# Gated cross-attention and expert layer on one core: three context tiles loaded two slots ahead, written-out loops, logits copied by ScalarE, heads times norm weight on GpSimd

### Which function is being tuned?

```python
# first layer; q = layernorm(x), k = v = ctx, per batch and head
gin = concatenate([q, k, v])
ig, fg = gin @ w_igate.T + b_igate, gin @ w_fgate.T + b_fgate
log_D = cumsum differences of log_sigmoid(fg) + ig, masked to s >= t
C = (q k^T / sqrt(128)) * exp(log_D - rowmax(log_D))
h = (C / (max(|C.sum|, exp(-rowmax)) + eps)) v
x = x + tanh(g_xattn) * (layernorm per head of h) * (1 + ln_weight)
# second layer; xf = layernorm(x)
gates = softmax(xf @ Wg.T); top 2 of 8 experts, 1075 places each
y = gelu(rows @ W1[e] + b1[e]) @ W2[e] + b2[e]
x = x + tanh(g_ffn) * (weighted sum of a row's two results)
```

### What does the change do?

Four edits, all in stage one:

1. `CTX_BUFS = 3`: three context tiles with a semaphore each. Slot b loads the context of batch b+2 instead of b+1, behind the same wait. Batch 0's context is loaded in slot -2, ahead of the constants; batch 1's behind the constants and ahead of the padding rows.
2. The loops on all engines are written out, a batch is a plain number, and the register waits with the extra semaphore increments behind them (`wait_apart`, `passed`) are gone.
3. `copy_logits` moves from VectorE to ScalarE, in a slot behind the copy of the first turned queries of `ahead`, and twice in the tail.
4. The product of the heads with `gvec` moves from VectorE to GpSimd (`weigh_heads`), for batches 0 to 6; batch 7 keeps it on VectorE. VectorE's addition takes its two operands in the other order.

```diff
+CTX_BUFS = 3
-        vs = [sb(f"vs{p}", [P, ST, NH, VW], F32, a_mem) for p in range(2)]
+        vs = [sb(f"vs{p}", [P, ST, NH, VW], F32, a_mem) for p in range(CTX_BUFS)]
...
             def load_ctx(b):
-                p = b[1] % 2
-                wait_apart(sp, head_summed, at(b, 4, -4))
+                p = b % CTX_BUFS
+                wait_past(sp, head_summed, at(b, 4, 4 - 4 * CTX_BUFS))
...
             def slot(b):
                 when(b, spread_maxima)
                 when(ahead, load_front)
-                when(front, load_ctx)
+                if ahead != 1:
+                    when(ahead, load_ctx)
...
             sp.dma_start(gvec[:, :], ln_w.partition_broadcast(P)).then_inc(const_in, 16)
+            load_ctx(1)
             sp.dma_start(xn_dram[TOK:TOK + P, :], zeros[:, :]).then_inc(xn_stored, 16)
...
-            for b in range(-1, 2):
-                slot((0, b))
-            with sp.Fori(0, (B - 4) // 2) as i:
-                slot((i, 2))
-                slot((i, 3))
-            for b in range(B - 2, B):
-                slot((0, b))
+            for b in range(-1, B):
+                slot(b)
...
+            def weigh_heads(b, half):
+                pool.wait_ge(heads_normed, at(b, 2, half + 1))
+                hs = heads[b % 2]
+                for t in range(half * ST // 2, (half + 1) * ST // 2):
+                    ins = G.tensor_tensor(hs[:, t, :, 0:DH], hs[:, t, :, 0:DH], gvec[:, :].rearrange("p (h c) -> p h c", h=NH), ALU.mult)
+                ins.then_inc(heads_weighed, 1)
+
             def slot(b):
-                if there(b):
-                    for h in range(NH):
-                        mask(b, h)
+                mask(b, 0)
+                mask(b, 1)
+                when(b - 1, weigh_heads, 0)
+                mask(b, 2)
+                when(b - 1, weigh_heads, 1)
+                mask(b, 3)
+
+            pool.wait_ge(consts_ready, 1)
...
+            def copy_logits(b):
+                act.wait_ge(logits_made, START + at(b, 1, 1))
+                A.copy(logits[:, 4 * b:4 * b + ST, :], logit_ps).then_inc(logits_copied, 1)
...
                 when(b, copy_head, 2)
                 when(ahead, copy_front, 0)
+                when(last, copy_logits)
                 when(b, copy_head, 3)
...
-            lows(4, 7)
+            lows(4, 5)
+            copy_logits(LAST_BATCH - 1)
+            lows(5, 7)
...
             copy_router(LAST_BATCH)
+            copy_logits(LAST_BATCH)
             lows(8, 14)
...
             def residual(b, half, chain):
-                if not (in_slot(b, B - 1) and half == 0):
-                    dve.wait_ge(heads_normed, at(b, 2, half + 1))
-                for t in tiles:
-                    ins = V.tensor_tensor(hs[:, t, :, 0:DH], hs[:, t, :, 0:DH], gvec[:, :].rearrange("p (h c) -> p h c", h=NH), ALU.mult)
-                chain(ins)
+                if b < B - 1:
+                    dve.wait_ge(heads_weighed, at(b, 2, half + 1))
+                else:
+                    if half == 1:
+                        dve.wait_ge(heads_normed, at(b, 2, half + 1))
+                    for t in tiles:
+                        ins = V.tensor_tensor(hs[:, t, :, 0:DH], hs[:, t, :, 0:DH], gvec[:, :].rearrange("p (h c) -> p h c", h=NH), ALU.mult)
+                    chain(ins)
                 for t in tiles:
-                    ins = V.tensor_tensor(mine, mine, hs[:, t, :, 0:DH], ALU.add)
+                    ins = V.tensor_tensor(mine, hs[:, t, :, 0:DH], mine, ALU.add)
...
                 when(back, second_stats, chain)
-                when(last, copy_logits)
                 when(front, gate_tops)
```

More of the change, by code:

```diff
@@ L327, in build @@
                     PS[:, SCORE + 1, S - P:S]]
[L331 to L332 removed]
         def at(b, each, more):
[L337 removed]
+            return b * each + more
         def at_own(b, each, more):
[L341 to L348, removed]
+            return b // 2 * each + more
+        LAST_BATCH = B - 1
         TABLE, RANKS = 0, (0, 6, 7)
@@ L488, in slot @@
+                sp.dma_start(xn_rows[b], xn[:, :, :]).then_inc(xn_stored, 16)
             def slot(b):
-                ahead, front, back, last = near(b, 2), near(b, 1), near(b, -1), near(b, -2)
+                ahead, front, back, last = b + 2, b + 1, b - 1, b - 2
                 when(b, spread_maxima)
                 when(ahead, load_front)
-                when(front, load_ctx)
+                if ahead != 1:
+                    when(ahead, load_ctx)
                 when(last, store_x1)
@@ L615, in _ @@
             G.memset(wrouter[:, :, :], 0.0)
-            for p in range(2):
+            for p in range(CTX_BUFS):
                 G.memset(vs[p][:, :, :, DH:VW], 1.0)
@@ L897, in slot @@
             def slot(b):
-                ahead, front, last = near(b, 2), near(b, 1), near(b, -2)
+                ahead, front, last = b + 2, b + 1, b - 2
                 spread = not there(b)
@@ L937, in slot @@
                 when(ahead, turn_front, 2)
-            slot((0, -2))
+            slot(-2)
             pe.wait_ge(consts_ready, 1)
-            for b in range(-1, 2):
-                slot((0, b))
-            with pe.Fori(0, (B - 4) // 2) as i:
-                slot((i, 2))
-                slot((i, 3))
-            for b in range(B - 2, B + 2):
-                slot((0, b))
+            for b in range(-1, B + 2):
+                slot(b)
             tables(6, 12)
@@ L1126, in slot @@
             def slot(b, chain):
-                ahead, front, back, last = near(b, 2), near(b, 1), near(b, -1), near(b, -2)
+                ahead, front, back, last = b + 2, b + 1, b - 1, b - 2
                 when(b, exponentials, 0)
-                if in_slot(b, B - 1):
+                if b == B - 1:
                     lows(0, 2)
@@ L1653, in _ @@
             dve.wait_ge(consts_ready, 1)
-            for b in range(-1, 2):
-                slot((0, b), link)
-            with dve.Fori(0, (B - 4) // 2) as i:
-                chain = Chain(dve, v_chain, i, 2 * V_SLOT)
-                slot((i, 2), chain)
-                slot((i, 3), chain)
-                chain.closed()
-            for b in range(B - 2, B):
-                slot((0, b), link)
+            for b in range(-1, B):
+                slot(b, link)
             head_stats(LAST_BATCH, LAST_STATS)
```

204 lines of the change are left out of this document (87 added, 117 removed).

### What did one profiled run look like?

How to read it: one execution, slowest core, us unless ns; L and a number is a source line. 1 busy time by engine, 2 the same in 40 slices (tenths; PEclk the granted TensorE clock), 3 DMA queues, 4 the chain that set the end, 5 groups by cost and what they waited for, 6 DMA issues and landing times.

```text
span 1920.3 us, 30355 instructions
## 1 busy us (share of the span) xinstructions
PE 1811.7 (94%) x11068; PEld 1570.8 (82%) x11068; DVE 1279.8 (67%) x2890; ACT 1101.8 (57%) x2022; POOL 686.1 (36%) x506
## 2 busy tenths in 40 slices
PE   4988987689999999999999999999999999999997
PEld 3766765578888888888888888888888888888886
DVE  4589888786667665766576657665766576657651
ACT  3567766665556555655555556555655555565542
POOL 0000110235443544354335443534353335333333
PEclk9999997689999999999999999999999999999999
DMA  5256353516554655465546555656555555555544
GB/s 173 88 173 223 131 176 118 151 30 132 100 111 92 121 101 112 90 122 96 116 89 118 102 112 96 117 97 116 94 114 98 115 101 110 98 111 91 96 74 58
DMA packets 177773, 214.36 MB, mean 112 GB/s; under 512 B 20464, under 2 KB 102512, under 8 KB 176608
## 3 DMA queue, kind: packets, MB, share of 16 engines
q0 software_dynamic: 50176, 90.77, 32.1%
q1 hardware_dynamic: 127456, 121.74, 20.2%
HBM read 123.10 MB, written 89.34 MB: 111 GB/s over the span
## 4 chain that ended last, share of the span: by engine, by line
PE 86%; DVE 5%; DMA 3%; ACT 3%; issue 1%; SPq 1%; POOL 0%; POOLq 0%; DVEq 0%; ACTq 0%
PE PS L1004 41%; PE PS L982 34%; PE PS L826 3%; DMA vs<-in_ctx_dram 2%; PE PS L817 2%; PE PS L960 2%; PE PS L765 1%; SPq L457 1%; PE PS L845 1%; PE PS L779 1%; DVE x_lo L1758 1%; DVE stats L1404 1%; ACT one_lo L1180 0%; DVE x_back L1517 0%; DVE h_lo L1765 0%
## 5 line engine op out<-in xcount | busy, mean ns | idle before, releaser
L679 POOL DMA_INDIRECT out_dram<-y_out,rows_now x288 | 482.0, 1674 | 816.1 <-ACT y_out L1319 744.4
L982 PE MATMUL PS<-x_hi,w_hi 128*128 128x270 f32 x1792 | 520.3, 290 | 6.2 <-DVE x_lo L1758 4.3
L982 PE MATMUL PS<-x_lo,w_hi 128*128 128x270 f32 x1792 | 516.8, 288 | 0.0
L982 PE MATMUL PS<-x_hi,w_lo 128*128 128x270 f32 x1792 | 516.5, 288 | 0.0
L1004 PE MATMUL PS<-w_hi,h_hi 128*120 128x512 f32 x1152 | 458.6, 398 | 6.7 <-DVE h_lo L1765 6.7
L1004 PE MATMUL PS<-w_lo,h_hi 128*120 128x512 f32 x1152 | 454.4, 394 | 0.0
L1004 PE MATMUL PS<-w_hi,h_lo 128*120 128x512 f32 x1152 | 453.8, 394 | 0.0
L982 PEld LDWEIGHTS PS<-x_hi,w_hi 128*128 128x128 f32 x1792 | 339.7, 190 | 31.3 <-issue 4.6
L982 PEld LDWEIGHTS PS<-x_lo,w_hi 128*128 128x128 f32 x1792 | 340.4, 190 | 21.1
L982 PEld LDWEIGHTS PS<-x_hi,w_lo 128*128 128x128 f32 x1792 | 339.2, 189 | 0.0
L1004 PEld LDWEIGHTS PS<-w_hi,h_lo 128*120 128x120 f32 x1152 | 209.2, 182 | 58.8
(11 more groups left out here) (194 smaller groups left out, 2281.7 us busy)
## 6 DMA issues: line engine op xcount, KB each, us to landing
w_raw<-in_L_ffn_W_dram SPq DMA_DIRECT2D x128, 256.0 KB, 4.0
w_raw<-in_L_ffn_W_dram SPq DMA_DIRECT2D x64, 512.0 KB, 4.7
x_front<-in_x_dram SPq DMA_DIRECT2D x8, 1024.0 KB, 7.0
vs<-in_ctx_dram SPq DMA_DIRECT2D x32, 256.0 KB, 5.0
maxima<-maxima_rows SPq DMA_DIRECT2D x8, 1024.0 KB, 4.7
x_back<-in_x_dram SPq DMA_DIRECT2D x8, 1024.0 KB, 9.0
out_dram<-x_back SPq DMA_DIRECT2D x8, 1024.0 KB, 7.0
xn_rows<-xn SPq DMA_DIRECT2D x8, 1024.0 KB, 9.6
```

What stands on the lines that cost most here:

```text
L679: G.indirect_dma_start(out=out[:, :], out_offset=bass.IndirectOffsetOnAxis(ap=rows_now[0:RT, u % HI:u % HI + 1], axis=0), in_=y_out[0:RT, ...
L982: ins = T.matmul(product_at(k, i), w[:, slot, a, kt * P:(kt + 1) * P], v[:, side, x, kt, :], start=(kt == 0 and n == 0), stop=(kt == 1 and ...
```

### How long did it take before?

| | |
|---|---|
| median of 3 runs | 1922.05 us (1919.88 to 1924.04) |
| span of the profiled execution | 1920.3 us |
| its own time | not listed apart from the runs above |
| TensorE busy | 1811.7 us (94%) |
| VectorE busy | 1279.8 us (67%) |
| ScalarE busy | 1101.8 us (57%) |
| GpSimd busy | 686.1 us (36%), nearly all of it in stage two |
| granted TensorE clock, mean | 0.973 |
| chain that ended last | TensorE 86%, VectorE 5%, DMA 3%, ScalarE 3% |

### What was expected?

It took a loop through VectorE, with GpSimd's product in it, to bound slots 2 to 5. Terms 8.1 + 4.4 + 1.7 + 0 - 1.1 - 1.1 = 12.0 us gave span 1908.3, time 1910 us; range 1901 to 1922, its own 1906 to 1914.

### What happened to the run time?

Faster: a run takes 0.6% less time than it did.

| | kernel before | changed kernel |
|---|---|---|
| median time, beside each other | 1920.97 us (1917.93 to 1924.04, 4 runs) | 1909.9 us (1908.9 to 1910.35, 4 runs) |
| ratio, 95% interval | | 0.994 (0.9926 to 0.9954) |
| span of the profiled execution | 1920.3 us | 1907.8 us (its time 1909.56 us) |
| mean granted clock | 0.973 | 0.974 |

The kernel is faster by 11.1 us, 0.6%, and the whole interval lies on that side. Every slot end moved, so the first view is the table of stretches again, cut at the changed kernel's own slot ends. A slot end is here the start of the transposes of the maxima, which come right behind the last head product; in the kernel before these began at 72.95, 106.22, 141.85, 175.79, 209.27, 244.22 and 278.81. Columns as in the earlier trace rows: bounds, length, busy us of PE, PEld, DVE, ACT, POOL with their counts, granted clock, DMA share, GB/s.

What follows compares the result with a forecast made beforehand.

Steps and rivals of the forecast that it cites:

- Start, 8.1: Up to 73.03 us: earlier context loads let slot 0's first head product start near 43.8 instead of 51.90; gain 8.1 us.
- the start gives little: Opening: batch 1's x rows or the constants land later than worked out; gain 2 to 4 us, about 1915 us; chance 0.13.
- Slots 2 to 5, 4.4: Slots of batches 2 to 5: VectorE's loop becomes 33.4 us, four slots take 133.6 instead of 138.0; gain 4.4 us.
- 28.4 + 4g: Loop in us through VectorE, ScalarE and GpSimd between weighings of head 3, with four GpSimd products in it; 33.4 us.
- g: Time of one GpSimd product of 128x512, two per half; taken as 1.25 us.
- TensorE's bound of 32.15: Slots of batches 2 to 5: TensorE alone, without 7.0 us context waits and 2.4 of logits waits, needs 32.15 us each.
- half of 4.8 us: TensorE's waits for the logits copy, slots of batches 2 to 5: moving it to ScalarE removes about half of 4.8 us.
- Slot 1, 1.7: Slot of batch 1, without work for the batch two back: ends at about 31.6 instead of 33.28 us; gain 1.7 us.
- Slot 6 and 7, 0 and -1.1: Slot 6: no context to load, zero gain. Slot 7: 2.5 us of GpSimd in, 1.3 of VectorE out; loss 1.1 us.
- Tail, -1.1: 316.95 to 382 us: ScalarE's copy of batch 7's logits delays its one-hot tiles 8 to 13; loss 1.1 us.
- Written-out loops, 0: Loops on all engines: writing them out costs or gains nothing visible; two slots' more instructions bounded by 0 and 1 us.

Runs made afterwards that it cites:

- the other opening order: Changed kernel with SP issuing batch 0's x rows, constants, batch 0's context, batch 1's x rows, batch 1's context, then padding: 1905.0 us, ratio 0.9911.
- a third product: Changed kernel with one more GpSimd product of 128x512 per half, into spare memory, ahead of the two that count: 1929.8 us, ratio 1.005.

### Why was the prediction right?

The number was right, 1910.0 for 1909.9, span gain 12.5 for 12.0. The loop that sets the slots of batches 2 to 5 was right too. The largest term was not: the start missed by 3.0 us, and that the sum still came out is luck, since 1.6 us in the tail, 1.1 in the expert loop, 0.75 in slots 2 to 5 and 0.5 in slot 6 made up for it.

- **Start, 8.1: measured 5.1.** This is the step that failed, and the term in it is x_front of batch 1: "issued near 16.1 instead of 12.8, it lands near 21.7". It was issued at 18.14 and worked on from 24.77, 6.3 us later than before where the prediction had 3.3. Of the 2.0 us on SP's queue 1.66 are the first issue of wload behind the four contexts, which took 2.00 us where the kernel before takes 0.34; landing took another 1.0 (6.6 us from issue to use, 5.7 before). The constants were late by the same queue: "about 2.3 us later, near 11.4" counted SP's issue time alone, and they were 4.8 later, 13.87, 3.9 of it in their issue. But TensorE was through with what needs them at 24.98, before the seed of batch 1 let ScalarE copy the gates, so they were not the last to arrive. Behind that, TensorE's clock was at half from 27 us on, where before it was full until about 32.7. The transposes of the maxima began at 36.91, 2.2 us later than before and not 2.2 earlier, and the first head product of slot 0 at 47.32 for 43.8; 0.7 came back later in the slot. With the other opening order the statistics of batch 1 began 6.6 us earlier and slot 0 ended 7.1 earlier, so that the order on SP's queue is the cause, and not TensorE's work, is shown. That x_front and not the constants carries it is read from the waits; no run moved one without the other. The rival "the start gives little" was half true, by its own mechanism.
- **Slots 2 to 5, 4.4: measured 5.15.** The loop 28.4 + 4g was right in form: a third product lengthened the slot one for one, and taking TensorE's waits away moved it by 0.3. g was 1.31 beside VectorE's tensor_scalar and 1.17 otherwise (halves of 2.61 and 2.33), where I took 1.25; 28.4 + 2.61 + 2.33 = 33.3 for 33.21. The reason for the gain was given too: two slots lost their 0.95 clock. That the slot is shorter by 1.07 us with the product left on VectorE, it did not work out.
The Trainium skill, "GPSIMD Engine Reference", "Performance versus the Vector engine", gives the price from which I had estimated 1.1 to 1.2 us; the trace agrees, 1.17 us in the half that runs beside no tensor_scalar of VectorE.
- **TensorE's bound of 32.15**: this took half of 4.8 us for the logits, of which only 3.6 lie in the four slots; by its own working it is 32.3. With the product back on VectorE and three tiles the slots were 32.21, and with the transposes moved 31.83. There TensorE was not the bound, since taking away its wait behind the maxima left them at 31.84.
- **Slot 1, 1.7: 1.75. Slot 6 and 7, 0 and -1.1: 0.54 and -1.65.** "There is no context to load" in slot 6 was wrong: the kernel before issues batch 7's context at 244.32, at the opening of slot 6, and TensorE waits 1.08 us for it at 251.55; with three tiles that wait is gone. In slot 7 the last head products took 3.87 us behind a wait of 1.11 for VectorE, at the lower clock; the stretch stands at 0.84, where before it stood at 0.87.
- **Tail, -1.1.** The logits copy did cost what was said, 1.06 us by the stretches of the kernel that moved it back; one-hot tiles began at 338.44, behind the copy at 338.36. Against it 1.6 us came back elsewhere between batch 7's end and the last gathered rows, and 1.1 us in the expert loop, which I had at nothing. Neither was tested.
- **Written-out loops, 0:** 1919.5 for 1922.2, interval 0.9973 to 1.0001. Within what can be told, with 2.5 us less in slots 2 to 5 of the one profile left unexplained.
- **The logits copy**, which the prediction credited with half of 4.8 us of wait: on TensorE's row that is so (3.6 us before, 1.7 left). As a part of the time it was worth nothing or less: with the product on VectorE, 1913.8 at the median with the copy on ScalarE and 1905.7 with it on VectorE, and the shortest run of the former, 1906.1, no better than the latter.

### What carries over to other kernels?

A wait that is taken from the engine that looks busiest pays only down to the next loop; write that loop out engine by engine, price the new hand-over, and then compare with the version that skips the hand-over, since a change made of several edits can gain as a whole while some of them cost. Loads that move to the front of an issuing queue pushed everything behind them later by more than their issue time here (3.9 us for 2.9): put first what the first instructions wait for, and padding last. Where TensorE's waits stand close together and its clock falls behind them, try to spread them by ordering independent transposes between them, and read the granted clock slot by slot before judging an edit by its time alone.

### What was not expected of the hardware?

- A product on GpSimd slows VectorE's one-input tensor_scalar beside it: four of 128x512 took 2.79 us for 1.92, with GpSimd's own two products 2.61 for 2.33.
The Trainium skill, "GPSIMD Engine Reference", "Specifications", names SBUF interfaces shared with VectorE, with contention when VectorE runs in a two-port mode or with two SBUF inputs. The trace agrees that the two slow each other, 2.79 for 1.92 us; this tensor_scalar has one tensor input, and which mode it ran in no row shows.
- The same three waits of TensorE (0.57, 0.99, 0.73 us) at the opening of a slot went with a clock of 1.00 in slots 3 to 6 of the changed kernel and in slot 6 of the kernel with the product on VectorE, and with a fall to half in slots 3 to 5 of the latter, in three of whose five runs the time shows it. Each fall cost about 1.7 us. What decides between the two is open. In the kernels that pulled the waits apart slots 2 to 6 had the full clock, but slot 1 fell in three of those five.
- An edit in the tail went with a batch 0 that ended 3.6 us later in the trace, behind a transfer of the maxima that was waited for 1.5 us longer, and with 3.4 us more in the median. Differences of some 3 us between kernels with the same opening are therefore no evidence on the edit; the stretch where the edit lies is.
